# Reordering the first stage of a fused attention kernel: queries ahead of values, query stacks between the first scores

### What is the reference?

```python
q = (query @ Wq + bq)            # 2 x 512 x 128, in 16 heads of 8
k = (key_value @ Wk + bk)        # 2 x 154 x 128
v = (key_value @ Wv + bv)
attn = jnp.clip(einsum('bhqd,bhkd->bhqk', q, k) * scale, -CLAMP, CLAMP)
x = x + softmax(attn) @ v @ Wo + bo
...
x = x + ffn(layernorm(x))                      # gated, integer weights
x = x + bitnet_cross_attention(layernorm(x), ctx)   # ternary weights: w_scale = mean(abs(W))
x = x + expert_attention(layernorm(x))         # 16 experts, gated
```

### What was edited?

On VectorE the query projection and its low part come ahead of the values, which are taken in two halves: one before the group loop, the other after the first group's maxima. The low part of the second batch's queries and the third key spread move into the loop, as does the square of the similarity matrix. Query stacks alternate between two PSUM banks, 6 and 7, in place of four; on TensorE stacks three to eight are issued in pairs behind the second, third and fourth tile of the first group's scores. ScalarE copies the high queries between the key stacks, and makes the magnitudes within the first three groups of the loop (three, two and two of them), and the gate's exponential in the fifth. GpSimd's `XB` waits for the first group's maxima.

```diff
--- before.py
+++ after.py
@@ -124,7 +124,10 @@
             t, rest = divmod(n - offset, PER_TILE)
             return t - 1 if rest == 0 and 0 <= t - 1 < NT else None
 
-        stack_bank = [6, 7, 4, 5]
+        def stack_bank(i):
+
+            return 6 + i % 2
+
         HB = 6
         TBK = 7
 
@@ -398,6 +401,7 @@
                 spread_keys(0, g)
 
             pool.wait_ge(S("ld_wo"), 32)
+            pool.wait_ge(S("mparts"), 1)
             pool.tensor_tensor(XB[:, :, :], X[:, :, :], rows_b[:, 1, :].unsqueeze(1).to_broadcast([R, NT, C]), ALU.add).then_inc(S("xb"), 1)
 
             for v in range(NI * NU):
@@ -509,25 +513,29 @@
                 act.wait_ge(S("q_stack"), NG * b + g + 1)
                 act.activation(QS[0:3 * KP, g, b * T:(b + 1) * T], bank(k, rows=3 * KP), ACT.Copy).then_inc(S("qs"), 1)
 
+            def key_stack(g):
+
+                act.wait_ge(S("k_stack_ps"), g + 1)
+                act.activation(KS[0:3 * KP, g, :, :].rearrange("p b k -> p (b k)"), bank(g, NC, rows=3 * KP), ACT.Copy)\
+                    .then_inc(S("k_stack"), 1)
+
+            def query_high(b):
+
+                act.wait_ge(S("q"), b + 1)
+                act.activation(QTh[:, b * T:(b + 1) * T], QT[:, b * T:(b + 1) * T], ACT.Copy).then_inc(S("q_hi"), 1)
+
             act.wait_ge(S("ln1_T"), 1)
             act.activation(XNT[:, 0:T], bank(1), ACT.Copy).then_inc(S("ln1_XT"), 1)
             act.wait_ge(S("keys"), 1)
             act.activation(KTh[:, :, :], KTs[:, :, :], ACT.Copy).then_inc(S("k_hi"), 1)
-            for g in range(NG):
-                act.wait_ge(S("k_stack_ps"), g + 1)
-                act.activation(KS[0:3 * KP, g, :, :].rearrange("p b k -> p (b k)"), bank(g, NC, rows=3 * KP), ACT.Copy)\
-                    .then_inc(S("k_stack"), 1)
-            for b in range(B):
-                act.wait_ge(S("q"), b + 1)
-                act.activation(QTh[:, b * T:(b + 1) * T], QT[:, b * T:(b + 1) * T], ACT.Copy).then_inc(S("q_hi"), 1)
-            for b in range(B):
-                for g in range(NG):
-                    query_stack(b, g, stack_bank[g])
-
-
-            act.wait_ge(S("ld_sim"), 32)
-            act.activation(sigg[:, :], sigg[:, :], ACT.Exp, scale=-1.0).then_inc(S("gate_exp"), 1)
-
+            key_stack(0)
+            query_high(0)
+            for g in range(1, NG):
+                key_stack(g)
+            query_stack(0, 0, stack_bank(0))
+            query_high(1)
+            for i in range(1, B * NG):
+                query_stack(i // NG, i % NG, stack_bank(i))
 
             def take_heads_sum(h):
 
@@ -555,8 +563,6 @@
                 act.wait_ge(S("mT_ps"), k + 1)
                 act.activation(QS[3 * KP:, g, b * T:(b + 1) * T], PS[3 * KP:, TBK, :], ACT.Copy).then_inc(S("mrows"), 1)
 
-            for j in range(5):
-                magnitudes(j)
             for k in range(NI):
                 maxima_rows(k)
                 if k in (2, 4, 6):
@@ -565,8 +571,12 @@
                 if k == 5:
                     take_heads(0)
                 exponentials(k, (3, 4))
-                if k < 2:
-                    magnitudes(5 + k)
+                if k < 3:
+                    for j in range(2 * k + (k > 0), 2 * k + 3):
+                        magnitudes(j)
+                if k == 4:
+                    act.wait_ge(S("ld_sim"), 32)
+                    act.activation(sigg[:, :], sigg[:, :], ACT.Exp, scale=-1.0).then_inc(S("gate_exp"), 1)
             take_heads_sum(3)
 
             def weight_high(e):
@@ -781,7 +791,11 @@
                                  start=False, stop=True)
 
             def stack_queries(b, g, k):
+                i = NG * b + g
                 pe.wait_ge(S("q_lo"), b + 1)
+                pe.wait_ge(S("q"), min(i + 1, B))
+                if i >= 2:
+                    pe.wait_ge(S("qs"), i - 1)
                 sl = slice(b * T, (b + 1) * T)
                 stack_rows(k, T, g, (5, 6), QTh[:, sl], QTl[:, sl]).then_inc(S("q_stack"), 1)
 
@@ -792,9 +806,8 @@
                 stack_rows(g, NC, g, (0, 2), KTh[:, :, :].rearrange("p b k -> p (b k)"),
                            KTl[:, :, :].rearrange("p b k -> p (b k)")).then_inc(S("k_stack_ps"), 1)
             query_projection(1, S("ln1_XTv"))
-            pe.wait_ge(S("q"), B)
             for g in range(2):
-                stack_queries(0, g, stack_bank[g])
+                stack_queries(0, g, stack_bank(g))
 
 
             pe.wait_ge(S("ld_wo"), 32)
@@ -999,22 +1012,24 @@
                     pv_tail(k - 2)
                 if k < NI:
                     scores(k, 1)
+                if k == 0:
+                    for i in range(2, 4):
+                        stack_queries(i // NG, i % NG, stack_bank(i))
+                if k == 1:
+                    pe.wait_ge(S("qs"), B * NG)
                 if k >= 1:
                     turn_maxima(k - 1)
                 if k >= 2:
                     pv_main(k - 2)
-                if k == 0:
+                if k == 1:
                     pe.wait_ge(S("vaug"), 1)
-                    for g in range(2, NG):
-                        stack_queries(0, g, stack_bank[g])
-                    for g in range(NG):
-                        pe.wait_ge(S("qs"), g + 1)
-                        stack_queries(1, g, stack_bank[g])
-                    pe.wait_ge(S("qs"), B * NG)
                 if k >= 1:
                     logits(k - 1, 0)
                 if k < NI:
                     scores(k, 2)
+                if k == 0:
+                    for i in range(4, 6):
+                        stack_queries(i // NG, i % NG, stack_bank(i))
                 if k >= 1:
                     logits(k - 1, 1)
                 if k == 1:
@@ -1032,6 +1047,9 @@
                     project(0)
                 if k < NI:
                     scores(k, 3)
+                if k == 0:
+                    for i in range(6, B * NG):
+                        stack_queries(i // NG, i % NG, stack_bank(i))
                 if k >= 1:
                     logits(k - 1, 2)
                     logits(k - 1, 3)
@@ -1281,8 +1299,8 @@
             v.tensor_tensor(KTl[:, :, :], KTs[:, :, :], KTh[:, :, :].bitcast(F32), ALU.subtract).then_inc(S("k_lo"), 1)
             v.wait_ge(S("ln1_T"), 2)
             v.tensor_copy(XNT[:, T:2 * T], bank(2)).then_inc(S("ln1_XTv"), 1)
-            v.wait_ge(S("v_ps"), 1)
-            for s in range(2):
+            def take_values(s):
+
                 for b in range(B):
                     v.tensor_tensor(VM[:, b, s::2, :, s * DW:s * DW + D],
                                     bank(4, C, b * C).rearrange("p (g j d) -> p g j d", g=NG, j=HG)[:, s::2, :, :],
@@ -1292,14 +1310,16 @@
                     src = bank(5, B * C).rearrange("p (b g j d) -> p b g j d", b=B, g=NG, j=HG)
                     bias = rows_b[:, 0, :].rearrange("p (g j d) -> p g j d", g=NG, j=HG)[q, s::2, j, :].unsqueeze(1).to_broadcast([KT, B, NG // 2, D])
                     last = v.tensor_tensor(VT[q, :, s::2, j * KP + s * DW:j * KP + s * DW + D], src[q, :, s::2, j, :], bias, ALU.add)
-            last.then_inc(S("vaug"), 1)
+                if s:
+                    last.then_inc(S("vaug"), 1)
+
             query_projection(0)
             v.wait_ge(S("consts"), 3)
             spread_keys(0)
             query_low(0)
             query_projection(1)
-            spread_keys(2)
-            query_low(1)
+            v.wait_ge(S("v_ps"), 1)
+            take_values(0)
 
             def mean_magnitudes():
                 v.wait_ge(S("sums_ps"), 1)
@@ -1420,12 +1440,11 @@
                     v.wait_ge(S("x2"), b + 1)
                     ln_stats_batch(3, b)
 
-            v.wait_ge(S("ld_sim"), 32)
-            v.wait_ge(S("ld_bl"), 16 * 9)
-            v.tensor_tensor(SIM2[:, :], SIM[:, :], SIM[:, :], ALU.mult).then_inc(S("sim2"), 1)
             for k in range(NI):
                 row_max(k, 0)
                 row_max(k, 1)
+                if k == 0:
+                    query_low(1)
                 row_max(k, 2)
                 if k == 1:
                     step_size(0)
@@ -1438,7 +1457,13 @@
                 row_max(k, 3)
                 split_maxima(k)
                 if k == 0:
+                    take_values(1)
+                    spread_keys(2)
                     context_largest()
+                if k == 1:
+                    v.wait_ge(S("ld_sim"), 32)
+                    v.wait_ge(S("ld_bl"), 16 * 9)
+                    v.tensor_tensor(SIM2[:, :], SIM[:, :], SIM[:, :], ALU.mult).then_inc(S("sim2"), 1)
                 if k == 4:
                     v.tensor_tensor(osc[:, 0:1], isc[:, 0:1], wsc[:, 0:1], ALU.mult).then_inc(S("osc"), 1)
                 if k == 3:
```

### What did one profiled run look like?

One profiled execution on the slowest core, in us unless ns is written; L12 is line 12 of the kernel. 1 busy time (PEld: TensorE's weight loads), 2 busy tenths in 40 slices (PEclk: granted clock), 3 DMA queues, 4 the chain that ended last, 5 costly groups with the idle time before them and its releaser, 6 DMA issues.

```text
span 292.0 us, 4133 instructions
## 1 busy us (share of the span) xinstructions
PE 245.1 (84%) x1250; PEld 174.0 (60%) x1250; DVE 222.2 (76%) x579; ACT 156.5 (54%) x396; POOL 166.4 (57%) x213
## 2 busy tenths in 40 slices
PE   0658699898878777769897898989999999998990
PEld 0525455545444447565564876767877877776770
DVE  6587587889735799684558859878888889889894
ACT  4034686566546525850708420756575666666780
POOL 5553088844594242395120480786767587766896
PEclk9995999999999999999979987999999999999997
DMA  6599300000000000000000000000000000000000
GB/s 202 99 285 290 81 4 0 0 2 0 1 0 2 0 0 0 3 0 0 3 0 0 2 0 0 2 0 1 0 2 2 0 0 2 1 0 18 12 18 27
DMA packets 16182, 7.75 MB, mean 27 GB/s; under 512 B 3041, under 2 KB 16033, under 8 KB 16161
## 3 DMA queue, kind: packets, MB, share of 16 engines
q1 hardware_dynamic: 14737, 6.40, 8.8%
q10 hardware_dynamic: 1424, 1.10, 1.2%
HBM read 6.97 MB, written 0.52 MB: 26 GB/s over the span
## 4 chain that ended last, share of the span: by engine, by line
PE 46%; DVE 26%; POOL 12%; ACT 7%; issue 4%; DMA 2%; SPq 1%; POOLq 0%; DVEq 0%; ACTq 0%
PE PS L1164 7%; PE PS L1165 7%; PE PS L1166 7%; PE PS L741 5%; POOL PT L406 4%; PE PS L867 3%; POOL ACP L463 2%; DVE ACO L1624 2%; DVE hmx L1543 2%; DVE mx L1317 2%; DMA rows_b<-in_L_xattn_bv 2%; POOL PO L473 2%; PE PS L853 2%; PE PS L820 2%; ACT YS L707 2%
## 5 line engine op out<-in xcount | busy, mean ns | idle before, releaser
L463 POOL TENSOR_TENSOR ACP<-ACP,YS 128x384 f32<-128x384 f32 x48 | 48.9, 1019 | 15.3 <-ACT YS L707 12.7
L707 ACT ACTIVATE YS<-PS,RW 128x384 f32<-128x384 f32 (+2 forms) x96 | 39.9, 473 | 26.8 <-PE PS L1166 21.7
L1621 DVE SCALAR_TENSOR_TENSOR ACD<-PS,RW,ACD 128x128 f32<-128x128 f32 (+2 forms) x88 | 41.5, 471 | 4.2 <-PE PS L1166 1.6
L1164 PE MATMUL PS<-WEh,XTh 128*128 128x512 f32 x96 | 42.2, 440 | 1.8 <-ACT YS L707 1.8
L406 POOL TENSOR_SCALAR PT<-PT 128x512 f32<-128x512 f32 x40 | 25.3, 632 | 27.0 <-ACT PT L551 24.9
L1165 PE MATMUL PS<-WEl,XTh 128*128 128x512 f32 x96 | 38.8, 404 | 0.0
L1166 PE MATMUL PS<-WEh,XTl 128*128 128x512 f32 x96 | 38.6, 402 | 0.0
L1317 DVE TENSOR_REDUCE mx<-PS 128x4 f32<-128x616 f32 x32 | 24.5, 792 | 9.7 <-PE PS L820 9.5
L551 ACT ACTIVATE PT<-PS 128x512 f32<-128x512 f32 x40 | 22.4, 597 | 9.0 <-PE PS L853 8.0
L1164 PEld LDWEIGHTS PS<-WEh,XTh 128*128 128x128 f32 x96 | 18.7, 195 | 6.2 <-ACT YS L707 2.2
L420 POOL TENSOR_TENSOR WEl<-WE,WEh 128x384 fp32r<-128x384 f32 x16 | 16.8, 1069 | 8.3 <-ACT WEh L576 8.3
(11 more groups left out here) (292 smaller groups left out, 568.9 us busy)
## 6 DMA issues: line engine op xcount, KB each, us to landing
WE<-in_L_ffn_q_proj SPq DMA_DIRECT2D x4, 256.0 KB, 4.8
WE<-in_L_ffn_k_proj SPq DMA_DIRECT2D x4, 256.0 KB, 4.9
WE<-in_L_ffn_v_proj SPq DMA_DIRECT2D x4, 256.0 KB, 5.1
OE<-in_L_ffn_o_proj SPq DMA_DIRECT2D x4, 256.0 KB, 4.6
X<-in_x SPq DMA_DIRECT2D x2, 256.0 KB, 3.1
WL<-in_L_xattn_W_f ACTq DMA_DIRECT2D x1, 512.0 KB, 4.8
out<-X SPq DMA_DIRECT2D x8, 64.0 KB, 1.5
WL<-in_L_xattn_W_f ACTq DMA_DIRECT2D x1, 256.0 KB, 4.9
```

Of the source, the lines that this page charges most:

```text
L463: added = pool.tensor_tensor(acc, first, part(e), ALU.add)
L707: last = act.activation(YS[:, slot, base + off:base + off + z - a], bank(2 + n % RING, z - a, off), ACT.Copy, scale=w[:, t, e:e + 1])
L1164: pe.matmul(bank(k), xh, wh, start=True, stop=False)
L1621: ins = v.scalar_tensor_tensor(acc, src, w, acc, ALU.mult, ALU.add)
```

### How fast was the old version?

| | |
|---|---|
| time, median of three runs | 294.39 us (293.9 to 296.34) |
| time of the profiled execution | 294.13 us |
| span of the profile, first to last instruction | 292.0 us |
| TensorE busy | 245.1 us (84%) |
| VectorE busy | 222.2 us (76%) |
| ScalarE busy | 156.5 us (54%) |
| GpSimd busy | 166.4 us (57%) |
| mean granted TensorE clock | 0.965 of full speed |

### What did the forecast say?

Three engines in turn set the pace: VectorE's queue, TensorE's run of stacks, then each group's chain. From 294.4 us, less 1.6 (4 early, 2.5 given back), plus 0.7 for magnitudes, it reached about 293.4 us; range 291.2 to 295.0.

### Did it help?

New time over old: 0.9892, so faster.

The changed kernel took 291.13 us (median of four runs, 290.07 to 294.12) against 294.69 us for the kernel before (four runs): a ratio of 0.9892, 95% interval 0.9849 to 0.9934, so 1.1% or 3.2 us faster by the ratio. A second set, twelve runs beside 27 of the kernel before, gave 292.24 against 294.62 us: 0.9909, interval 0.9881 to 0.9936. The ratios are taken over the fast runs of both kernels (one of the twelve was slow) and not from the medians. The gain is therefore 2.7 to 3.2 us by the ratios, and 2.4 to 3.6 us by the medians.

A forecast was written before the change was run, and what follows sets the result against it.

The forecast's parts named there:

- within 1%: Whole kernel: time within 1% of the kernel before, chance 0.75; faster by over 1% had 0.2, slower by over 1% 0.05.
- this idle: VectorE's 4.39 us wait before its third row maximum, during TensorE's run of six query stacks; most of it would go.
- The early lead: First group: its maxima would be split some 4 us earlier, with less idle and the residual out of the early contention.
- What is given back: Between first and second group's maxima, VectorE limiting: 2.5 us lost to moved values, key spread and residual, leaving about 1.6.
- the contention: Between first and second group's maxima: part of GpSimd's 2.81 us residual would again hold VectorE, within the 2.5 us.
- The magnitudes: Third group, on ScalarE: magnitudes between exponentials and next maxima copy push logits from 52.52 to about 53.2, losing 0.7 us.
- The rest carries to the end: After the early groups: nothing later changes, so the remaining 1.6 us gain and 0.7 us loss reach the final time.

### Why the prediction had the way right and the size too small

The prediction forecast 293.4 us, a gain of 1.0 us, with 291.2 to 295.0 us as its range and "within 1%" at 0.75. Measured were 291.13 us (0.07 us below the range) and, with more runs, 292.24 us (inside it): by the ratios gains of 3.2 and 2.7 us, 1.1% and 0.9%, on either side of the 1%. The way was right, the likeliest size was about a third of what came, and the error is in two terms of the sum and in a third that it did not have. The terms as written also leave 1.5 us and not 1.6 (4 less 2.5), and so add up to 293.6 us; that slip of 0.2 us is small beside the others.

**The main cause is the order on TensorE.** Before, six query stacks stood in one run between the second and third score tile, and VectorE idled 4.39 us ahead of its third row maximum. With the stacks in pairs behind the tiles, VectorE's waits among the first group's row maxima are 0.43 and 0.84 us. With the run alone put back, and everything else left as changed, VectorE idled 3.02 us and the kernel took 294.55 us against 293.48 of the kernel before, a ratio of 1.0005 (0.9965 to 1.0045): the whole gain went, although the first row maximum came as early as in the changed kernel (at 21.72 us in both) and the stacks ran at full clock. The prediction named this idle as what the change removes, and that step held. Shown is that the gain needs the interleave, not that the interleave alone gives it: 1.10 us of that run was TensorE waiting for the low part of the second batch's queries, which the change had moved behind the first row maxima, and the interleave alone was not put into the kernel before.

**The early lead was mis-sized.** The prediction put the split of the first maxima 4 us earlier; it came 7.0 us earlier, at 26.92 in place of 33.91 us. Of this, 4.2 us were there at the first row maximum already (21.72 in place of 25.89 us), ahead of the idle that the prediction priced: VectorE had less to do before it, and the first low part of the queries took 0.68 us in place of 1.70. The other 2.8 us lie between this maximum and the split. There the prediction priced the idle, but not that the stacks themselves ran at half the granted clock (0.50 from 24 to 28 us, about 0.43 us between matmuls) and now run at full clock (0.23 us apart). Spare matmuls in the gap ahead of the stacks, put into the kernel before, cut the idle to 2.06 us and brought the split 2.3 us forward by the clock alone; by the last product of that execution nothing of it was left (84.59 against 84.62 us).

**What is given back was also mis-sized.** The prediction let 2.5 us of the lead go into the work moved between the first and second group's maxima. It was 3.5: the second maxima began at 30.82 in place of 34.35 us. Half of the values took 1.05 us (26.84 to 27.89) where 1.1 was forecast, and the key spread without its wait about 1.05 us (0.26 for the small part, 0.79 for the large) where 1.2 was forecast. What was too small is the contention, to which the forecast left 0.2 us: the small spread, held beside GpSimd's residual, took 1.63 us, of which 1.37 is waiting, since it took 0.26 us where VectorE began it before GpSimd's residual started. The Trainium skill, "SBUF — State Buffer", section "SBUF: two separate sides", says that VectorE and GpSimd share a pair of ports as an exclusive lock held for the whole instruction, and that the later one fully blocks where VectorE's operation has two SBUF inputs and GpSimd's reads SBUF. The trace agrees: the residual ran 27.07 to 29.43 and the spread ended at 29.55, while the `VT` part of the values, with one input from PSUM, took 0.78 us beside the residual, as it did without one. So 3.5 us of the lead were left, where the prediction had 1.6.

**The term that was missing is the clock behind the new gap.** The moved work left TensorE idle for 2.48 us ahead of 31.67 us, and the granted clock fell to 0.50 behind it; in one trace of the changed kernel past 37 us, in another only to within 36. With ten spare matmuls in that gap the clock stayed at 1.00, and the first product of exponentials and values came 20.7 us after VectorE began the low part of the keys, against 22.9 and 21.3 us without: 0.6 to 2.3 us of the lead are lost there. This is why the profiled pair shows a lead of only 1.2 us at the last product of the attention (83.44 against 84.62), and another trace 3.0 us (81.62). The larger lead and the larger losses point opposite ways. In the profiled pair the first product came 1.6 us earlier (38.34 against 39.98), the very figure that the prediction had left over, but as 7.0 less 3.5 less 1.9 us: that agreement is luck.

**The magnitudes** were forecast to cost 0.7 us in the third group. They cost 0.46, ahead of the fourth group's logits: these follow the start of the product by 1.45 us, and by 0.99 where the magnitudes were put back. The mechanism held.

**"The rest carries to the end" held in one execution of two.** In the profiled execution the 1.2 us were lost again at 88 to 93 us, where the clock was low and eight matmuls took 5.07 in place of 3.60 us: 208.6 us follow the start of the last product there, and 207.4 in the kernel before. Another trace of the changed kernel has 207.4 us too.

**One part of the change works against it.** Putting both halves of the values back ahead of the queries, all else as changed, took 288.97 us, a ratio of 0.9819 (0.9769 to 0.9869) to the kernel before (four runs). Queries ahead of values was thus not what the kernel gained by: the deferred half stood where VectorE had become the limit, let GpSimd's residual get in front of the key spread, and opened the gap that cost TensorE its clock. How the gain divides between the waiting and the clock in that run was not measured apart, nor what the later start of GpSimd's residual is worth by itself.

### What carries over to other kernels?

When one engine's fixed order holds a run of matmuls between two tiles that another engine waits for, spread the run between the tiles; without that, nothing of the gain was left here. Work that is put off should not be put off to just behind the first results, if the engine that does it is then the limit: count what the engine ahead will do in that gap, and what clock it will have behind it. Judge a lead of 1 to 3 us by several traces, since the low stretches of one kernel differ from execution to execution by as much.

### What did the runs show of the hardware?

Filling one gap of TensorE did not keep the clock up for long. In the kernel before with its 4.1 us gap filled, the stacks ran at 1.00 of the granted clock (2.4 GHz), and the clock then fell to 0.50 (1.2 GHz) from 33 to 39 us although no pause of TensorE between 28 and 33 us was longer than 0.75 us; between those pauses it had little work (busy for 2.38 us from 28 to 32). Busy throughout from 33 us on, it was back at 1.00 by 40. The Trainium skill, "TensorE: Matmul & The Clock Gate", Part 1, says that the throttled state is the default and that activity releases it; this trace agrees, with a low stretch behind sparse work and full clock after dense work. The length of such a stretch also differed for one and the same kernel, over 6 us in one trace and under 4 in another.

Which of VectorE's key spread and GpSimd's residual waits goes by who starts first: the small spread took 0.26 us when it began 0.23 us ahead of the residual, and 1.63 us when it began 0.85 us behind it; the residual took 2.97 us in the first case, where the large spread (0.79 us) began 0.05 us ahead of it, and 2.36 in the second.
